# Four transformer-like blocks on one core: the mixed rows of the retention layers in one PSUM bank, and the layer steps over other banks

## The edit

`mix` writes to bank 6 for every group, and its reader (the copy to `Yt`) becomes an entry of `FILLS`. Bank 7 joins the banks of the other steps, which are dealt out anew: the four `rotate` products go to 1, 4, 5, 7 where they went to 1, 4, 5, 1; `gate` to 7; `keys` to 1 and 7; `states` to 5 and 7; `ffn_up` to 7 and 5; `ffn_down` to 4. The expert results still take 6 and 7 in turn and now wait for whatever held the bank last. The times of `SCHEDULE` are others. On the engines this swaps little within the layers: TensorE takes `keys` before `scores` part 0, and ScalarE `square` before `keys`; where the layers overlap the tree and the experts, a few more neighbours change places.

```diff
--- before.py
+++ after.py
@@ -157,16 +157,25 @@
         return self.sem, count
 
 
+class Results:
+
+    def __init__(self, sems):
+        self.sems = sems
+
+    def at(self, layer, g, k):
+        return self.sems[g], k
+
+
 
 
 
 SCHEDULE = (
-    (0.287, "stats1", 0), (0.431, "norm1", 0), (0.556, "turn1", 0), (0.753, "rotate", 0), (1.143, "spread", 0),
-    (1.223, "spread", 1), (1.382, "keys", 0), (1.334, "scores", 0), (1.504, "values", 0), (1.146, "gate", 0),
-    (1.533, "scores", 1), (1.577, "states", 0), (1.971, "mix", 0), (2.032, "gather", 0), (2.079, "heads", 0),
-    (2.477, "square", 0), (2.526, "var", 0), (2.998, "unit", 0), (3.295, "out_turn", 0), (3.329, "scale", 0),
-    (3.468, "out", 0), (3.514, "stats2", 0), (3.598, "norm2", 0), (3.874, "ffn_turn", 0), (4.056, "ffn_up", 0),
-    (4.179, "ffn_down", 0),)
+    (0.318, "stats1", 0), (0.427, "norm1", 0), (0.539, "turn1", 0), (0.773, "rotate", 0), (1.092, "spread", 0),
+    (1.161, "spread", 1), (1.317, "keys", 0), (1.381, "scores", 0), (1.527, "values", 0), (1.147, "gate", 0),
+    (1.534, "scores", 1), (1.599, "states", 0), (1.972, "mix", 0), (2.014, "gather", 0), (2.080, "heads", 0),
+    (2.261, "square", 0), (2.513, "var", 0), (2.940, "unit", 0), (3.180, "out_turn", 0), (3.368, "scale", 0),
+    (3.437, "out", 0), (3.488, "stats2", 0), (3.601, "norm2", 0), (3.873, "ffn_turn", 0), (4.042, "ffn_up", 0),
+    (4.174, "ffn_down", 0),)
 
 
 def layer_order():
@@ -406,10 +415,10 @@
         FILLS = {
             "turn1": ((0, hn_rows, 1),), "heads": ((0, centred, 1),), "out_turn": ((0, gy_affine, 1),),
             "ffn_turn": ((0, f_rows, 1),),
-            "rotate": ((1, rotated, 1), (4, rotated, 2), (5, rotated, 3), (1, rotated, 4)),
-            "values": ((4, v_ready, 1),), "gate": ((1, sg_ready, 1),),
-            "keys": ((4, k_tokens, 1), (1, k_tokens, 2)), "states": ((4, states, 1), (5, states, 2)),
-            "out": ((5, r_mid, 1),), "ffn_up": ((1, gelu_ready, 1), (4, gelu_ready, 2)), "ffn_down": ((5, r_newer, 1),)}
+            "rotate": ((1, rotated, 1), (4, rotated, 2), (5, rotated, 3), (7, rotated, 4)),
+            "values": ((4, v_ready, 1),), "gate": ((7, sg_ready, 1),),
+            "keys": ((1, k_tokens, 1), (7, k_tokens, 2)), "states": ((5, states, 1), (7, states, 2)),
+            "mix": ((6, yt_rows, 1),), "out": ((5, r_mid, 1),), "ffn_up": ((7, gelu_ready, 1), (5, gelu_ready, 2)), "ffn_down": ((4, r_newer, 1),)}
 
         d_normed, d_turned, d_rows, logits_done, shifted, exps, chosen, oh_turned, oh_rows = (
             per_group("d_normed"), per_group("d_turned"), per_group("d_rows"), per_group("expert_logits"),
@@ -814,7 +823,7 @@
                             act.copy(Kt[:, g % 2 * 2 + b, :], bank[FILLS[what][b][0]][:, 0:(SEQ_CHUNKS - 1) * P]).then_inc(k_tokens.sem, 1)
                     if what == "gather":
                         act.wait_ge(*added.at(layer, g))
-                        act.copy(Yt[:, half], bank[6 + g % 2]).then_inc(yt_rows.sem, 1)
+                        act.copy(Yt[:, half], bank[FILLS["mix"][0][0]]).then_inc(yt_rows.sem, 1)
                     if what == "square":
                         act.wait_ge(*centred.at(layer, g))
                         act.square(Ys, Yc[:, group(g)]).then_inc(squared.sem, 1)
@@ -1448,9 +1457,9 @@
                     if what == "mix":
 
 
-                        pe.wait_ge(*yt_rows.at(layer, g - 2))
+                        rows_y = claim(what, 0, layer, g)
                         for b in range(2):
-                            y = bank[6 + g % 2][:, b * S:(b + 1) * S]
+                            y = rows_y[:, b * S:(b + 1) * S]
                             pe.wait_ge(*states.at(layer, g, b + 1))
                             for c in range(SEQ_CHUNKS - 1):
                                 later = slice((c + 1) * CHUNK, S)
@@ -1538,13 +1547,11 @@
                               stop=True).then_inc(hidden[g], 1)
                 if what == "expert":
 
-                    n = RESULTS.index((g, part))
-                    dst = bank[6 + n % 2]
-                    if n >= 2:
-                        before, e = RESULTS[n - 2]
-                        pe.wait_ge(mixed[before], e + 1)
-                    else:
-                        pe.wait_ge(*yt_rows.at((LAYERS - 1, 0), G - 1))
+                    b = 6 + RESULTS.index((g, part)) % 2
+                    dst = bank[b]
+                    for event, of, at_group, nth in held.get(b, ()):
+                        pe.wait_ge(*event.at(of, at_group, nth))
+                    held[b] = [(Results(mixed), one, g, part + 1)]
                     if part == 0:
                         pe.wait_ge(*oh_rows.at(one, g))
                         tokens(dst, [Oht[0:EXPERTS, group(g)]], [Wd[0:EXPERTS, WD["b2"]]]).then_inc(expert_out[g], 1)
```

## The computation

```python
def _retention(x, Wq, Wk, Wv, Wg, Wo, gn_s, gn_b, Dm, cos, sin):
    Q = _rotate(Q, cos, sin); K = _rotate(K, cos, -sin)
    att = jnp.einsum('bnhd,bmhd->bhnm', Q, K) * Dm
    Y = jnp.einsum('bhnm,bmhd->bnhd', att, V)
    Y = (Y - mu) * jax.lax.rsqrt(var + EPS)          # per head
    Y = Y.reshape(B, S, D) * gn_s + gn_b
    return jax.nn.swish(x @ Wg) * Y @ Wo
for i in range(4):
    Yr = _retention(_layer_norm(X, ...), ...) + X
    X = jax.nn.gelu(_layer_norm(Yr, ...) @ W1[i]) @ W2[i] + Yr
```

## Baseline

| what | value |
|---|---|
| time, median of 3 | 781.1 us (779.81 to 781.23) |
| profiled execution: time, span | 781.24 us, 779.4 us |
| TensorE matmul (PE), busy | 658.2 us, 84% |
| VectorE (DVE), busy | 622.9 us, 80% |
| ScalarE (ACT), busy | 417.2 us, 54% |
| GpSimd (POOL), busy | 429.1 us, 55% |
| PE and DVE busy, 420 to 560 us of the span (layers) | 134.08 and 113.89 of 140 us |
| PE and DVE busy, 700 to 740 us (experts) | 37.88 and 35.44 of 40 us |

### Its profile

One profiled execution on the slowest core, in us unless ns is written; L12 is line 12 of the kernel. 1 busy time (PEld: TensorE's weight loads), 2 busy tenths in 40 slices (PEclk: granted clock), 3 DMA queues, 4 the chain that ended last, 5 costly groups with the idle time before them and its releaser, 6 DMA issues. The chain is left out here.

```text
span 779.4 us, 13077 instructions
## 1 busy us (share of the span) xinstructions
PE 658.2 (84%) x4791; PEld 430.8 (55%) x4800; DVE 622.9 (80%) x1519; ACT 417.2 (54%) x729; POOL 429.1 (55%) x380
## 2 busy tenths in 40 slices
PE   4997798898988833748899999999999999899994
PEld 1444444444444332634667667777666666667773
DVE  6479798999989686467688888888888888779886
ACT  1996786776767305444454444444444444355551
POOL 6113587696887848464665555555555555551222
PEclk9997799999999986789999999999999999999997
DMA  9003132332344100000000000000000000000001
GB/s 324 7 5 54 35 100 89 86 96 81 84 100 85 55 2 0 0 1 1 2 1 22 1 6 15 22 2 4 15 2 21 2 7 13 1 1 1 1 25 32
DMA packets 17297, 27.36 MB, mean 35 GB/s; under 512 B 2320, under 2 KB 7056, under 8 KB 16976
## 3 DMA queue, kind: packets, MB, share of 16 engines
q1 hardware_dynamic: 17232, 26.51, 12.8%
HBM read 25.32 MB, written 1.18 MB: 34 GB/s over the span
## 5 line engine op out<-in xcount | busy, mean ns | idle before, releaser
L573 POOL TENSOR_TENSOR arena<-arena 128x1024 f32<-128x1024 f32 x64 | 150.0, 2359 | 52.3 <-PE psum L1322 27.3
L991 DVE TENSOR_TENSOR_SCAN arena<-arena,psum 128x1024 f32<-128x1024 f32 x64 | 141.8, 2267 | 3.3 <-issue 2.0
L1322 PE MATMUL psum<-arena,Cs 128*128 128x512 f32 x256 | 121.9, 599 | 1.2 <-POOL arena L573 1.2
L510 POOL TENSOR_TENSOR ve<-mv,eps 128x4 f32<-128x4 f32 x52 | 16.0, 307 | 191.7 <-DVE mv L889 191.7
L705 ACT ACTIVATE arena<-arena 128x510 f32<-128x510 f32 x128 | 84.8, 711 | 51.8 <-DVE arena L991 49.8
L620 POOL TENSOR_TENSOR arena<-arena,mhalf 128x32 f32<-128x32 f32 x16 | 86.8, 5428 | 2.3 <-DVE arena L1108 2.3
L1214 PE MATMUL psum<-Cs,arena 128*128 128x128 f32 x240 | 39.6, 290 | 42.9 <-ACT arena L748 25.9
L1407 PE MATMUL psum<-arena,Wl 128*128 128x512 f32 x128 | 67.4, 639 | 8.6 <-DVE arena L1092 5.3
L1322 PEld LDWEIGHTS psum<-arena,Cs 128*128 128x128 f32 x256 | 45.2, 191 | 46.3 <-issue 35.0
L1214 PEld LDWEIGHTS psum<-Cs,arena 128*128 128x128 f32 x240 | 28.6, 147 | 62.6 <-issue 28.3
L1305 PE MATMUL psum<-Cs,arena 128*128 128x128 f32 x256 | 35.2, 284 | 23.9 <-ACT arena L727 20.7
(11 more groups left out here) (172 smaller groups left out, 1415.6 us busy)
## 6 DMA issues: line engine op xcount, KB each, us to landing
arena<-c_rows_by_state SPq DMA_DIRECT2D x32, 512.0 KB, 4.8
Wl<-wl SPq DMA_DIRECT2D x4, 384.0 KB, 3.2
Wd<-wd SPq DMA_DIRECT2D x1, 1100.0 KB, 10.8
X<-x SPq DMA_DIRECT2D x4, 256.0 KB, 6.4
Sel<-sel SPq DMA_DIRECT2D x1, 1024.0 KB, 8.3
Wl<-wl SPq DMA_DIRECT2D x4, 256.0 KB, 3.0
out<-X SPq DMA_DIRECT2D x4, 256.0 KB, 2.3
Cs<-const SPq DMA_DIRECT2D x1, 614.0 KB, 9.2
```

What stands on the lines that cost most here:

```text
L573: pool.tensor_tensor(Hc[:, h], Hs[:, r, h], Crows[:, r], ALU.mult).then_inc(hc_ready, 1)
L991: dve.tensor_tensor_scan(Hs[:, turn % 2, h], Da[:, h], rows_of(turn, h), 0.0, ALU.mult, ALU.add).then_inc(scanned, 1)
L1322: ins = pe.matmul(bank[h], ident, Hc[:, h, group(e)], start=False, stop=False, skip_group_check=True)
```

## A guess before measuring

The prediction took the layers to be bound by TensorE and VectorE waiting for each other in a ring; 14.4 us saved there less 2 us given back among the experts made 12.4 us off, so 769 us, between 763 and 777.

## Timing with the edit

The kernel now needs 1.2% less time.

The changed kernel takes 770.96 us (median of 10) beside 781.16 us for the kernel before (median of 10): a ratio of 0.9878, 95% interval 0.9851 to 0.9905, 10.2 us less.

The account below looks back on a forecast made before the run.

Parts of the forecast that it names:

- 1.2 us a group: Layers, four rotate products of one group: without waits for their banks they take 3.44 us where they took 4.64.
- a ring of TensorE and VectorE: Layers: TensorE and VectorE wait for each other; VectorE stops once per group at the head sums, 35.6 us in 13 waits.
- the wait at the rotate products: Layers: TensorE held 17.9 us in 24 waits by VectorE's masking of states, 11.2 us in 12 by its reading of bank 1.
- The rival: Layers: another engine closes the ring, nothing saved, two collisions among the experts cost 2.0 us each: 785 us; chance of slower 0.07.
- twelve groups, 14.4 us: Layers: 12 groups each save 1.2 us between the states and the head sums, 14.4 us in all.
- VectorE's wait shrinks from 2.7 to about 1.5 us: Layers, VectorE's wait per group at the head sums: it shrinks but stays, so the saving passes through.
- the new order of the steps gains nothing: Layers: keys before scores fills a short hole and gains nothing, as TensorE waits for VectorE's scaled rows right after.
- Two collisions in bank 7 among the experts: At the end, two up-projections fall into bank 7 between expert results: one more VectorE wait for expert products, 2 us given back.

## Looking back

### Why the prediction was right

It forecast 769 us, 763 to 777; 770.96 came, where the kernel before took 781.16. The main cause of the gain: in each group of 512 tokens TensorE no longer waits in the middle of the four rotate products, 1.2 us a group, on a ring of TensorE and VectorE that sets the period of the layers. VectorE's head sums, one per group and layer, come every 19.61 us in place of 20.81, and the stretch from the first to the last of the 16 fell from 307.8 to 292.7 us. With the new banks alone, the steps in their old order, the kernel took 772.51 us, with the same period of 19.61.

- **That the two engines drive each other in a ring, and that the wait at the rotate products lies on it:** shown. With the same four banks dealt out so that the first product waits for VectorE's masking of the states, TensorE stood 1.5 us per group, the period grew to 21.35 us, and the kernel took 793.79 us, 22.8 more than the changed one. The rival, that another engine closes the ring once TensorE is early, falls: the change shortened the period by the whole 1.20 us.
- **1.2 us a group, from 4.64 us for four products down to 3.44:** measured 3.43 us. The prediction counted twelve groups, 14.4 us; the whole stretch from the first to the last head sum gave 15.06. That the two sums lie so close is in part luck: twelve was the count of waits in the window that was read, while the gain came from 15 periods with about 1.0 us each on average; not all of them gained 1.2, and about one in four still took 20.0 to 20.1 us. No run here shows why those are longer.
- **That VectorE's wait shrinks from 2.7 to about 1.5 us and does not vanish:** measured 1.60 in most groups. As that wait remained, the whole saving passed into the period.
- **That the new order of the steps gains nothing:** right in the layers: with the new order alone, in the old banks, the period stayed at 20.80 us, and the kernel took 781.69 us, not to be told from the 780.58 of the kernel before, run beside it. But the prediction had no term for the order among the experts, and the trace of that kernel shows one: VectorE takes two expert results ahead of the scaling of the last group, TensorE stands 1.7 us for it, and the stretch from the last head sum to the end is 1.75 us longer with the order alone. This was missed. It rests on traces, and no time shows it: with the old banks the difference is within the noise, and with the new banks the new order took 770.96 us and the old one 772.51.
- **Two collisions in bank 7 among the experts (an up-projection of the last layer and an expert result wait for each other there), 2 us given back:** the mechanism was right, the size too small. With the first half of the last layer's up-projection in bank 1 the kernel took 767.64 us, so the sharing costs 3.3 us. The estimate priced one wait; each of the two holds VectorE about 1.4 us longer.

The sum of the prediction was 14.4 - 2 = 12.4 us. With the sizes from the traces: 15.1 saved in the layers, 3.1 back for bank 7 (from the last head sum to the end, 102.85 us in a run that shares bank 7 beside 99.78 in one that does not, both at the full clock among the collisions) and 1.7 back for the order (99.78 beside 98.06 in the kernel before), 10.3 us; 10.2 was measured. The measured gain has an interval of about 7.4 to 11.6 us, so the close agreement says less than it seems to.

The Trainium skill, "Perfetto Trace Analysis", section Optimizing Tensor Performance, advises that independent matmul groups rotate through different PSUM banks, so that reading one out overlaps the next group's matmuls. The traces agree: with the first and the fourth product in one bank TensorE's weight load waited 11.2 us in 12 groups for the reading of the first, and with four banks that wait is gone. They add that which bank goes to which step matters as much: the same four banks in another order gave 793.79 us or 770.96.

### What to carry to other kernels

When several steps share PSUM banks in an in-order engine, look at each bank's previous reader at the moment the next write is issued: write first into the banks whose readers are on another engine and long done, and last those whose reader is just at work, so that the writes cover it. What such a wait is worth is read at the engine that waits for the result: here VectorE's own wait of 2.7 us was longer than the saving of 1.2, and the saving passed through whole. A bank taken from a steady stage is paid for in the stage that uses it otherwise, so check the ending as well.

### What the runs showed of the hardware

TensorE's clock can fall behind a short hole. Among the experts, twice an up-projection of the last layer waits until VectorE has read an expert result out of the same PSUM bank, and TensorE stands about 2.4 us. In the profiled execution of the changed kernel the stretch around the second of these holes reads (length, PE, PEld, DVE, ACT, POOL busy, granted clock, DMA share, GB/s):

```profile
715.00:725.00 10.00, 7.56 (x31) 4.27 (x30) 4.69 (x20) 4.92 (x6) 1.21 (x2) 0.83 0.00 0
```

With the rotate products' banks dealt out the other way round, the same steps with a hole of the same 2.44 us read:

```profile
736.00:746.00 10.00, 7.82 (x46) 5.80 (x47) 5.80 (x25) 6.90 (x9) 0.15 (x1) 1.00 0.01 2
```

In the first, single matmuls of the up-projection took up to 1101 ns where 592 is usual, and the granted clock from 719 to 721 us was 0.50, the lower of the two levels, 1.2 and 2.4 GHz; in the second, at most 667 ns. The run with the new banks and the old order had a mean of 0.83 from 715 to 725 us as well; with the up-projection in bank 1, which has no such hole there, the same steps ran at 1.00. So behind one and the same hole the four matmuls took 1.96 us in one execution and 3.65 in another, 1.7 us more. The Trainium skill, "TensorE: Matmul & The Clock Gate", section The HAM clock gate, says that the clock is gated by how busy TensorE has been; the traces agree in that at this place it fell only where there was a hole (0.83 beside 1.00), and show that after such a hole it need not fall (1.00 with the same 2.44 us).
